# Attention and ternary FFN on one core: where odd slots issue their residual tiles and weight pieces

### What does this kernel compute?

```python
q = einsum('bsh,he->bse', x, w_q); k, v = split(einsum('bsh,he->bse', x, w_kv))
scores = einsum('bqgpd,bkgd->bgqpk', q, k) * SCALE        # causal mask, softmax -> probs
ctx = einsum('bgqpk,bkgd->bqgpd', probs, v)
x = layernorm(x + einsum('bse,eh->bsh', ctx, w_dense))
hidden = silu(x @ ternary(W_up).T) * (x @ ternary(W_gate).T)
x = layernorm(x + hidden @ ternary(W_down).T)
```

### What does the change do?

The residual tiles and weight pieces become a function, `other_loads(g, n)`. An even slot calls it for itself where the loads stood, behind its `send`. An odd slot doesn't call it; the next even slot does so on its behalf, behind its read-backs and its fetch of `vals`, and ahead of its own `send`. The order among these transfers, their waits and their sizes stay. The loads of odd slots are: weight pieces of slots 1 (two), 7, 9 and 11 of each group (in the last group only slot 1), and residual tiles of heads 5, 7, 9, 11, 13 (two), 15, 17 and 19.

```diff
+            def other_loads(g, n):
+                for b, t in resid_loads.get(g * N + n, ()):
+                    if b < 2:
+                        sp.wait_ge(x_split_pool, (b + 2) * KT)
+                    else:
+                        sp.wait_ge(turn_ready, turn_of["v", B - 1, QT - 1] + 1)
+                    sp.dma_start(resid_of(b)[:, t, :], x_nat[b][:, t, :]).then_inc(resid_loaded[b][t], 16)
+                for m in loads.get(n, ()):
+                    if m < len(current) or g < G - 1:
+                        piece = (current + ahead)[m]
+                        i = order_of(piece, "loop", g)
+                        sp.wait_ge(w_split, i - RAW + 1)
+                        sp.dma_start(raw_of(i), source(piece, g)).then_inc(raw_landed[i % RAW], 16)
 ...
                     for k, t in fetches.get(head, ()):
                         fetch_v(k, t)
+                    if n % 2 == 0 and head:
+                        other_loads(*divmod(head - 1, N))
                     if head == G * N - 1:
                         read_back(head - 1, head // 2, 0)
                     send(head, head // 2, n % 2)
 ...
-                    for b, t in resid_loads.get(head, ()):
 ...
-                    for m in loads.get(n, ()):
 ...
+                    if n % 2 == 0:
+                        other_loads(g, n)
```

More of the change, by code:

```diff
@@ L563, in _ @@
             fetches = {k * HPG + 2: [(k, t) for t in range(QT)] for k in range(G * B)}
-            for g in range(G):
[L565 to L569, removed]
+            def other_loads(g, n):
[11 more added lines that the diff above has]
+                        sp.dma_start(raw_of(i), source(piece, g)).then_inc(raw_landed[i % RAW], 16)
+            for g in range(G):
                 for n in range(N):
```

### What does the profiler show before the change?

The page is one execution under the profiler, slowest core; times in us unless marked ns, Lnnn a source line. Parts: engine busy times, 40 slices in busy tenths (PEclk is TensorE's granted clock), DMA queues, the critical chain, the costliest instruction groups (busy, mean ns, idle before and its releaser), DMA issues.

```text
span 1048.8 us, 15023 instructions
## 1 busy us (share of the span) xinstructions
PE 1024.0 (98%) x4774; PEld 852.5 (81%) x4774; DVE 827.0 (79%) x2217; ACT 515.6 (49%) x1234; POOL 477.2 (45%) x370
## 2 busy tenths in 40 slices
PE   8998999999999999999999999999999999999997
PEld 7887878888888888888888888778888878888785
DVE  6678767888998998988988999775576697478876
ACT  6476454546556655665654555543423442332443
POOL 5156223334325334343443454351379675658532
PEclk9999999999999999999999999999999999999999
DMA  7987766877776775885774654711021012011013
GB/s 261 279 251 228 216 175 194 216 206 208 195 197 181 188 201 174 218 218 154 179 216 136 176 151 122 196 40 41 1 73 49 1 41 63 18 34 47 11 41 121
DMA packets 95807, 149.89 MB, mean 143 GB/s; under 512 B 9200, under 2 KB 60400, under 8 KB 95728
## 3 DMA queue, kind: packets, MB, share of 16 engines
q1 hardware_dynamic: 88816, 136.35, 45.8%
q10 hardware_dynamic: 6912, 12.59, 4.2%
HBM read 94.37 MB, written 54.53 MB: 142 GB/s over the span
## 4 chain that ended last, share of the span: by engine, by line
PE 59%; DVE 12%; DMA 12%; POOL 6%; SPq 5%; issue 4%; ACT 3%; POOLq 0%; DVEq 0%; ACTq 0%
PE ps L1601 42%; PE ps L1818 10%; DMA pt_lo<-aside 8%; PE ps L1635 6%; SPq L549 3%; DVE probs L1304 3%; DVE turned L1315 2%; POOL pt_lo L686 2%; DMA aside<-turned 2%; ACT pt_hi L952 1%; ACT probs L1061 1%; POOL raw L710 1%; DVE qt_lo L1163 1%; DMA fraw<-in_w_gate 1%; DVE probs L1337 1%
## 5 line engine op out<-in xcount | busy, mean ns | idle before, releaser
L686 POOL TENSOR_TENSOR pt_lo<-pt_lo,pt_hi 128x512 fp32r<-128x512 f32 (+1 forms) x128 | 200.4, 1593 | 312.9 <-ACT pt_hi L952 311.4
L1061 ACT ACTIVATE probs<-probs,negmax 128x128 f32<-128x128 f32 (+3 forms) x256 | 141.9, 556 | 98.1 <-DVE negmax L1342 98.0
L1304 DVE TENSOR_SCALAR probs<-probs,rinv 128x128 f32<-128x128 f32 (+3 forms) x256 | 142.4, 578 | 0.0
L1601 PE MATMUL ps<-xt_hi,wa_hi 128*128 128x512 f32 x352 | 137.5, 391 | 0.6 <-DVE raw L1288 0.6
L1601 PE MATMUL ps<-xt_lo,wa_hi 128*128 128x512 f32 x352 | 137.7, 391 | 0.0
L1601 PE MATMUL ps<-xt_hi,wa_lo 128*128 128x512 f32 x352 | 137.5, 390 | 0.0
L1315 DVE STREAM_TRANSPOSE turned<-probs 128x256 f32<-128x256 f32 (+1 forms) x384 | 133.1, 377 | 2.2
L952 ACT CAST pt_hi<-pt_lo 128x512 fp32r<-128x512 f32 (+1 forms) x128 | 86.9, 727 | 93.2 <-DMA pt_lo<-aside 92.7
L710 POOL TENSOR_SCALAR raw<-fraw,nthr 128x512 f32<-128x512 f32 x48 | 85.7, 1789 | 45.7 <-issue 18.9
L1337 DVE CUSTOM_DVE_ANT_0 probs<-ps,mask 128x256 f32<-128x256 f32 (+2 forms) x192 | 103.1, 551 | 2.3 <-issue 0.7
L1601 PE MATMUL ps<-wd_hi,mid_hi 128*128 128x512 f32 x256 | 99.9, 390 | 1.2 <-DVE xt_lo L1163 1.2
(11 more groups left out here) (244 smaller groups left out, 2334.8 us busy)
## 6 DMA issues: line engine op xcount, KB each, us to landing
aside<-turned SPq DMA_DIRECT2D x64, 640.0 KB, 3.6
pt_lo<-aside SPq DMA_DIRECT2D x256, 160.0 KB, 4.9
v_aside<-stage SPq DMA_DIRECT2D x16, 512.0 KB, 4.3
vals<-v_aside SPq DMA_DIRECT2D x64, 128.0 KB, 5.5
resid<-in_x_t SPq DMA_DIRECT2D x16, 256.0 KB, 5.0
raw<-in_w_q SPq DMA_DIRECT2D x16, 256.0 KB, 4.6
fraw<-in_w_up ACTq DMA_DIRECT2D x16, 256.0 KB, 4.1
raw<-in_w_dense SPq DMA_DIRECT2D x16, 256.0 KB, 4.7
```

The lines of the kernel that those rows point to most:

```text
L686: nc.gpsimd.tensor_tensor(to, to.bitcast(F32), in_quarters(pt_hi[:, par, :], lo, hi).bitcast(F32), ALU.subtract).then_inc(pt_split, 1)
L1061: nc.scalar.activation(t, t, ACT.Exp, bias=negmax[:, n % 2, i:i + 1], scale=SCALE, accum_out=rowsum[:, n % 2, i:i + 1]).then_inc(exp_done, 1)
L1304: nc.vector.tensor_scalar(t, t, rinv[:, par, i:i + 1], None, ALU.mult).then_inc(normed, 1)
L1601: last = mm(bank_ap, w, v, start=n == 0, stop=n == len(terms) - 1)
```

### How long did it take before?

| | before |
|---|---|
| median of 3 runs | 1049.54 us (1049.14 to 1054.05) |
| profiled execution: time / span | 1050.62 / 1048.8 us |
| TensorE matmul busy | 1024.0 us (98%) |
| VectorE / ScalarE / GpSimd busy | 827.0 / 515.6 / 477.2 us |
| granted TensorE clock, mean | 0.995 |
| attention slots | about 40 to 690 us of the span |

### What happened to the run time?

The edit saved 0.55% of the run time.

The changed kernel takes 1045.82 us (median of 7 runs, 1043.2 to 1046.15) against 1050.03 us (7 runs, 1048.43 to 1054.05). The medians differ by 4.2 us, 0.40%. The ratio estimated from all runs, which is not the quotient of the medians, is 0.9945, 95% interval 0.9926 to 0.9964. The profiled execution has 1046.02 us and a span of 1044.2 us; the mean granted clock is 0.995 as before.

A forecast was written before the change was run, and what follows sets the result against it. TensorE was taken to bound the kernel. Five earlier fetches of the values, some 4.5 us together, were counted half: 1049.5 less 2 gives 1047.5 us, range 1043.8 to 1050.6; earlier read-backs elsewhere counted nothing.

The forecast's parts named there:

- TensorE bounds the kernel and little can be given back: In the steady part TensorE idles only 7.2 us in the first 210 us, so queue moves can give back little.
- nearly nothing comes after 250 us: After 250 us almost no gain is left: TensorE idles only 1.6 us in the next 350 us.
- the values are fetched earlier and half of this counts, 2 us,: In the first 250 us five fetches of `vals` go out 0.5 to 1.5 us earlier, some 4.5 us; half counted, 2 us.
- a tile ahead costs a read-back 8.77 instead of 6.42 us: In the queue, a read-back behind two residual tiles landed after 8.77 us, one with none ahead after 6.42 us.
- earlier read-backs release ScalarE, not TensorE, and bring nothing: In the other pairs, read-backs that come earlier release only ScalarE, so they bring no gain.
- late tiles would hold up ScalarE and VectorE: Loads issued a slot later delay exponentials; 1 us stalls in four groups and some residual tiles give 1055 us; slower by over 0.5%: 0.06.

### Why was the prediction right in sign and range, and half in size?

The prediction was 1047.5 us, 2 us less than before, within 1043.8 to 1050.6; measured were 1045.82 us and 4.2 us less. By the medians that is 0.40%, within the 0.5% that was given a chance of 0.82; by the ratio of the runs, 0.9945, it is 0.55%, just past it, where the chance was 0.12. That the number fell inside the range was partly luck: in the profiles the gain came by a step that had been put at nothing.

**The main cause** (attention runs in 64 slots, one per head; a pair is two heads, whose probabilities are read back together). In the kernel before, the residual tiles and weight pieces of an odd slot, 256 KB each, go to the DMA engines ahead of the next read-backs. These then land after a median of 5.7 us (5.4 in a second profile), against 4.1 us with the loads behind them (165 to 345 us). A read-back's landing lies in a ring of transfer, ScalarE, VectorE, send and transfer, whose turn took 20.0 us (19.75 in the second profile) where TensorE alone needs 19.2 for the same two slots. In the profile of the kernel before that the comparison rests on, TensorE lost 4.4 us to it in slots 13 to 30, and in the second 1.15; in the changed kernel it lost 0.05 us, and its chain there is TensorE alone. It is the bytes: with 8 KB transfers issued where the loads had stood, the kernel took 1043.72 us and kept the gain. That a late read-back holds up the sends is borne out by the kernel with the exponentials moved ahead of the split: its sends of slots 17 to 29 went out 9.6 to 11.6 us after the start of their slot, against 11.5 to 14.5 us. It was slower all the same (1070.09 us), since the split then came late for the product.

**That TensorE bounds the kernel and little can be given back** held. **That nearly nothing comes after 250 us** did not: 1.9 us of the lead arose between 262 and 342 us. TensorE's short waits there have other names (the split, the next q), and none of them is left in the changed kernel.

**That the values are fetched earlier and half of this counts, 2 us,** was the term of the sum, and it was placed and priced wrongly. In the first three fetches little moved: at the products of slots 3, 7 and 11, where the values landed last or nearly so, TensorE waited 0.2, 2.5 and 1.8 us before, and 0, 1.9 and 2.2 us after. The fetches of slots 14 and 18 landed 4.0 and 6.5 us earlier instead of the 0.5 to 1.5 us of issue that were counted, of which the stalls could use 0.9 and 1.0 us. So the 2 us were nearly met by these two stalls, but by luck: the fetches came early because the read-backs ahead of them did. With the read-backs ahead of the loads and the fetch still behind them, neither stall was there. Ten of the 26 loads stood ahead of no fetch at all, only ahead of read-backs, and were put at nothing. Still, the place ahead of the fetch has a price: with the loads behind the read-backs but ahead of the fetch, slots 3 to 12 lost 9.6 us (a lower clock behind the longer wait included) against 5.7, and the kernel took 1048.07 us.

**That a tile ahead costs a read-back 8.77 instead of 6.42 us** compared two tiles with one, and not with none. The read-back of 6.42 us, issued at 249.21 us, had the residual tile of slot 19 ahead of it in the queue; the chain of waits does not pass through that tile, so its rows do not show it (kernel before: start us, us, what):

```profile
244.24 0.43 SPq L601 DMA_DIRECT2D resid_late<-in_x  x1
244.78 4.86 SPq L549 DMA_DIRECT2D pt_lo<-aside  x8
```

**That earlier read-backs release ScalarE, not TensorE, and bring nothing** is the step that failed. It took the wait of an engine that is not the bottleneck for a free one, while the chain of waits of the same profile showed that engine's wait inside the ring that set the pace. With only the read-backs put ahead of the loads, TensorE's loss in slots 13 to 30 was already gone (0.02 us).

**That late tiles would hold up ScalarE and VectorE** did not come about: in the changed kernel no wait of TensorE between 40 and 345 us is put down to a residual sum or a weight piece. In the kernel with small transfers two waits for a residual sum took 1.5 us in all.

**What stays open** is how the 4.2 us divide. A second profile of the kernel before lost only 1.15 us in slots 13 to 30, so the gain there was 1.1 us against one execution and 4.4 against the other. In slots 3 to 12 the two profiles of before lost 6.9 and 7.2 us and that of the changed kernel 5.7, but the five other kernels gave 3.3 to 9.6 there, and one profile each does not settle a difference of 1.3 us. Where only the read-backs were put first and the fetch stayed behind the loads, the time can't be told from the kernel before (ratio 0.9991, 0.9974 to 1.0007), so how much the ring alone is worth in time is not shown. The mean granted clock of the runs is the same for the kernel before and the changed one (0.996 to 0.997) and explains nothing between these two.

### What carries over to other kernels?

Put loads that nobody waits for soon behind the transfers that close a ring of engines, even on one queue and even where the loads' issue takes only half a microsecond: their bytes delay what stands behind them. Before calling a wait on a slack engine free, follow the chain through a whole period and compare the ring's period with that of the bottleneck; if they lie within some per cent (here 20.0 and 19.2 us), a small shift decides whether stalls appear, half of a change can remove them as fully as the whole, and one profile is not enough. A row of the chain does not show what stood ahead of a transfer; the queue's own order does.

### What did the runs show of the hardware?

A 256 KB load ahead on the same queue cost the transfers behind it more than its issue of about 0.4 us. In four pairs of heads (7, 9, 11 and 13) one such load stood between a send and the read-backs: the first four read-backs had landed, in the mean, 8.4 us after the first was issued (7.8 in the second profile of the kernel before), 6.7 with nothing between and 6.6 with an 8 KB transfer there. Single pairs scatter: pair 7 took 8.57 and, in the second profile, 6.76 us with the load, 6.09 without. And not the whole fall of the landing times is due to the load: pair 10 has none ahead in either kernel, and its first four landed after 6.94 us before and 4.81 after, when the ring was no longer late and the read-backs no longer followed close behind the send. The Trainium skill (DMA: Bandwidth & Descriptors, section Queues, rings and completion order) says that on each DMA engine the descriptors of one issuing queue are consumed in ring order. These runs agree with that, as the read-backs waited for the bytes ahead of them.

A wait of TensorE can cost more than itself. Behind the wait of 1.9 us in slot 7 of attention the changed kernel's granted clock is partly 1.2 GHz, a mean of 0.76 over 7 us (first fence: stretch and length in us, busy us and count of TensorE matmul, weight load, VectorE, ScalarE and GpSimd, then the clock, the DMA share and GB/s); the kernel with small transfers waited 1.7 us there and kept 2.4 GHz (second). Slot 7 took 14.47 and 12.72 us, so of the 1.75 us between them 0.2 are the wait and about 1.5 the clock. The length of the wait alone does not tell when this happens: the kernel with the exponentials first waited 2.7 us in the same slot, and its clock was 1.00 over the same stretch.

```profile
99.00:106.00 7.00, 6.05 (x25) 5.20 (x26) 5.57 (x16) 5.13 (x16) 4.44 (x4) 0.76 0.69 255
```

```profile
99.00:106.00 7.00, 7.00 (x37) 6.04 (x38) 6.54 (x20) 4.67 (x15) 3.43 (x3) 1.00 0.55 214
```

The Trainium skill (TensorE: Matmul & The Clock Gate, section Terms) puts the penalty at the throttled time times the missing share of pulses. By the first row that is 0.24 of 7 us, an estimate of 1.7 us, which the 1.5 us measured here roughly bear out.
